# A gated convolution block on eight cores: block weights built by two wide instructions, and the last two pairs projected in plain fp32

## The edit

The taps of the 128 x 128 blocks are now laid out on the host place by place (zero where a block has no tap), so that VectorE builds each half of all blocks with one multiplication by a repeated identity, in place of 36 small ones; `zb` isn't cleared any more. In the start, several instructions of the five streams change places. For the last two pairs the output projection takes its two operands unsplit, in one plain fp32 product each; the high and low parts of these pairs are no longer made, the last pair's SiLU output goes to `xn`, and the end's streams are reordered.

```diff
+PLAIN = 2
-        wblk = sb("wblk", [128, G, KH * KW])
+        wblk = sb("wblk", [128, 2, G * 2 * ROWS * PH])
...
+        def s1_of(m):
+            last = xn[:, :].rearrange("p (r t j) -> p r t j", r=ROWS, t=PH)
+            return last if m == PAIRS - 1 else s1[:, :, :, :]
...
# GpSimd
-            nc.gpsimd.memset(zb[:, :, :, :], 0.0).then_inc(zeroed, 1)
...
             inverse_rms(2)
+            blocks_low(0)
             inverse_rms(3)
             block_low(0)
             normalise(3)
-            blocks_low(0)
+            blocks_low(1)
             block_low(1)
             inverse_rms(4)
             xn_low(3)
-            blocks_low(1)
...
             block_low(PAIRS)
-            s1_low(PAIRS - 2)
             z0_low(PAIRS - 3)
-            z0_low(PAIRS - 2)
# ScalarE: the start
             half_up(0, 0)
+            blocks_high(0)
+            xn_high(1)
             tanh(0, 1)
-            xn_high(1)
-            blocks_high(0)
             half_up(0, 1)
             tanh(1, 0)
+            half_up(1, 0)
+            block_high(0)
             xn_high(2)
-            block_high(0)
-            half_up(1, 0)
+            square(4)
+            blocks_high(1)
             tanh(1, 1)
             half_up(1, 1)
-            square(4)
-            blocks_high(1)
# ScalarE: the end
-            block_high(PAIRS)
             first_tap(PAIRS - 1)
             silu_block(PAIRS - 2, 0)
+            block_high(PAIRS)
             silu_block(PAIRS - 2, 1)
-            silu_taps(PAIRS - 2)
             silu_block(PAIRS - 2, 2)
             silu_block(PAIRS - 2, 3)
-            s1_high(PAIRS - 2)
+            silu_taps(PAIRS - 2)
...
             silu_taps(PAIRS - 1)
-            z0_high(PAIRS - 2)
-            s1_high(PAIRS - 1)
-            z0_high(PAIRS - 1)
# VectorE
-            def build_blocks(fi, dp, dj):
...
+            def build_blocks(dp):
+                dve.wait_ge(zeroed, 128 // Q + 1)
+                dve.wait_ge(weights_loaded, 16 * LOADS)
+                places = G * 2 * ROWS * PH
+                nc.vector.tensor_tensor(zb[:, dp, :, :].rearrange("p g (d c) -> p (g d) c", c=Q),
+                                        eye[:, :].unsqueeze(1).to_broadcast([128, places, Q]),
+                                        wblk[:, dp, :].unsqueeze(2).to_broadcast([128, places, Q]), ALU.mult
+                                        ).then_inc(built, 1)
...
-            build_blocks(0, 0, 0)
+            build_blocks(0)
             prepare_weights()
             mean_squares(2)
-            build_blocks(0, 0, 1)
+            build_blocks(1)
             normalise(0)
-            build_blocks(1, 0, 0)
             xn_low(0)
             mean_squares(3)
-            build_blocks(1, 0, 1)
             normalise(1)
-            build_blocks(0, 1, 0)
             gate0(0)
             xn_low(1)
             gate1(0)
             normalise(2)
-            build_blocks(0, 1, 1)
+            gate0(1)
             xn_low(2)
-            gate0(1)
-            build_blocks(1, 1, 0)
-            build_blocks(1, 1, 1)
+            mean_squares(4)
             gate1(1)
-            mean_squares(4)
             prepare_wout()
...
+            add_residual(PAIRS - 3, 0)
             tap(PAIRS - 1, 7)
-            add_residual(PAIRS - 3, 0)
             add_residual(PAIRS - 3, 1)
-            s1_low(PAIRS - 1)
             add_residual(PAIRS - 2, 0)
             add_residual(PAIRS - 2, 1)
-            z0_low(PAIRS - 1)
# TensorE, project_out
+                plain = m >= PAIRS - PLAIN
+                pe.wait_ge(*((z1_ready, m + 1) if plain else (s1_lo_ready, m + 1)))
...
+                if plain:
+                    nc.tensor.matmul(bank, wout[:, 1, :], s1_of(m)[:, r, :, :], start=True, stop=False)
+                    pe.wait_ge(z_moved[m % 2], Z_MOVES * (m // 2 + 1))
+                    nc.tensor.matmul(bank, wout[:, 0, :], z0[:, m % 2, PH * r:PH * (r + 1), :], start=False,
+                                     stop=True).then_inc(p_o_ready, 1)
+                    return
# TensorE, the start
             sum_squares(2)
+            project_b(0, 0)
             sum_squares(3)
-            project_b(0, 0)
+            project_b(0, 1)
             project_a(0, 0)
-            project_b(0, 1)
             project_a(0, 1)
```

More of the change, by code:

```diff
@@ L268, in _ @@
             spread_rinv(0)
+            send_rinv(1)
             gather_ms(2)
-            send_rinv(1)
             load(4)
@@ L472, in silu_taps @@
                 act.wait_ge(tap_done, len(TAPS) * (m + 1))
-                if m >= 1:
+                if m == PAIRS - 1:
+                    act.wait_ge(xn_lo_ready, FRONTS)
+                elif m >= 1:
                     act.wait_ge(s1_lo_ready, m)
-                nc.scalar.activation(s1[:, :, :, :], z1[:, :, :].rearrange("p r (j t) -> p r t j", t=PH),
+                nc.scalar.activation(s1_of(m), z1[:, :, :].rearrange("p r (j t) -> p r t j", t=PH),
                                      ACT.Silu, bias=bdw_sb[:, 1:2]).then_inc(z1_ready, 1)
@@ L494, in blocks_high @@
             def blocks_high(dp):
-                act.wait_ge(built, 4 * (dp + 1))
+                act.wait_ge(built, dp + 1)
                 nc.scalar.activation(block_hi[:, :, dp, :, :].rearrange("p g d m -> p g (d m)"), zb[:, dp, :, :],
@@ L591, in prepare_weights @@
                                         ).then_inc(win_ready, 1)
-            def blocks_zeroed():
-                dve.wait_ge(zeroed, 128 // Q + 2)
             def prepare_wout():
@@ L707, in _ @@
             mean_squares(0)
-            blocks_zeroed()
             mean_squares(1)
-            build_blocks(0, 0, 0)
+            build_blocks(0)
             prepare_weights()
             mean_squares(2)
-            build_blocks(0, 0, 1)
+            build_blocks(1)
             normalise(0)
-            build_blocks(1, 0, 0)
             xn_low(0)
             mean_squares(3)
-            build_blocks(1, 0, 1)
             normalise(1)
-            build_blocks(0, 1, 0)
             gate0(0)
@@ L843, in project_out @@
                     pe.wait_ge(wout_ready, 1)
-                pe.wait_ge(s1_lo_ready, m + 1)
+                plain = m >= PAIRS - PLAIN
+                pe.wait_ge(*((z1_ready, m + 1) if plain else (s1_lo_ready, m + 1)))
                 if n == TWO_OUT + 1:
@@ L916 @@
     for w in (w_dw, w_dw[:, :, ::-1]):
-        w = w.reshape(HB, 128, KH * KW)
-        turned.append({"w_dw": np.ascontiguousarray(w[1]),
-                       "w_blk": np.concatenate([w[0].reshape(Q, G, KH * KW)] * (ROWS * PH))})
+        w_blk = np.zeros((ROWS, PH, Q, 2, G, 2, ROWS, PH), np.float32)
+        for fi, ti, dp, dj, fo, to in np.ndindex(ROWS, PH, 2, 2, ROWS, PH):
+            kh, kw = ROWS * dp + fi - fo, PH * (dj - 1) + ti - to + KW - 1
+            if 0 <= kh < KH and 0 <= kw < KW:
+                w_blk[fi, ti, :, dp, :, dj, fo, to] = w[0].reshape(Q, G, KH, KW)[:, :, kh, kw]
+        turned.append({"w_dw": np.ascontiguousarray(w[1].reshape(128, KH * KW)),
+                       "w_blk": w_blk.reshape(128, 2, G * 2 * ROWS * PH)})
     shared = {
```

## The computation

```python
ms = jnp.mean(jnp.square(x), axis=1, keepdims=True)          # x: (4, 128, 128, 512) = B, C, F, T
y = x * jax.lax.rsqrt(ms + EPS) * g_norm[None, :, None, None]
ab = jnp.einsum('oc,bcft->boft', w_in, y) + b_in[...]        # w_in: (512, 128)
a, b = ab[:, :H], ab[:, H:]                                  # H = 256
y = a * jax.nn.sigmoid(b)
y = conv_general_dilated(y, w_dw, (1, 1), padding=[(1, 1), (2, 0)],
                         feature_group_count=H) + b_dw[...]  # depthwise, 3 x 3
y = jax.nn.silu(y)
out = jnp.einsum('co,boft->bcft', w_out, y) + b_out[...]     # w_out: (128, 256)
return x + out
```

## Where the time went without the edit

| what | before |
|---|---|
| time, median of 3 runs (us) | 537.16 (536.84 to 538.8) |
| time of the profiled execution (us) | 538.97 |
| its span on the slowest core (us) | 536.8 |
| spans of the eight cores (us) | 531.0 to 536.8 |
| granted TensorE clock, by core | 0.981 to 0.990 |
| busy share of PE, DVE, ACT, POOL | 92%, 91%, 79%, 79% |
| TensorE's busy time in 10:20, 20:30, 30:40 us | 2.38, 5.08, 8.18 us |
| in 480:500, 500:510, 510:520 us | 20.00, 10.00, 10.00 us |
| in 520:530, 530:537 us | 5.29, 3.53 us |
| granted clock in 510:520, 520:530, 530:537 us | 1.00, 0.83, 0.75 |

### One profiled run, no edit

One profiled execution on the slowest core, in us unless ns is written; L12 is line 12 of the kernel. 1 busy time (PEld: TensorE's weight loads), 2 busy tenths in 40 slices (PEclk: granted clock), 3 DMA queues, 4 the chain that ended last, 5 costly groups with the idle time before them and its releaser, 6 DMA issues.

```text
span 536.8 us, 8790 instructions; the slowest of 8 cores (531.0 to 536.8 us)
## 1 busy us (share of the span) xinstructions
PE 494.0 (92%) x2964; PEld 411.8 (77%) x2964; DVE 487.1 (91%) x524; ACT 426.5 (79%) x499; POOL 425.5 (79%) x202
## 2 busy tenths in 40 slices
PE   1466689999999999999999999999999999999976
PEld 0243578888888888888888888888888788888964
DVE  3469889999999999999999999999999899999973
ACT  3276578898888888888988888888898788888750
POOL 4336669988888899899888888988989798986550
PEclk9999799999999999999999999999999999999997
DMA  6653566677766777776676667777678866655441
GB/s 134 134 118 80 118 158 158 172 176 168 188 170 186 182 179 197 178 173 169 165 183 172 184 183 173 197 197 158 146 186 182 183 165 177 143 158 119 115 120 78
DMA packets 62575, 86.20 MB, mean 161 GB/s; under 512 B 15940, under 2 KB 49348, under 8 KB 62532
## 3 DMA queue, kind: packets, MB, share of 16 engines
q1 hardware_dynamic: 62532, 85.65, 64.7%
HBM read 34.50 MB, written 16.91 MB: 96 GB/s over the span
## 4 chain that ended last, share of the span: by engine, by line
PE 81%; POOL 3%; issue 2%; ACT 2%; POOLq 0%; DVE 0%; ACTq 0%
PE p_blk L833 31%; PE p_b L772 15%; PE p_a L772 15%; PE p_o L854 8%; PE p_o L851 7%; PE p_blk L785 3%; POOL z_lo L355 1%; POOL s_lo L347 1%; ACT z_hi L492 1%; PE p_a L833 1%; PE p_b L851 0%; POOL xn L324 0%; POOLq L87 0%; POOL xn_lo L331 0%; PE p_b L854 0%
## 5 line engine op out<-in xcount | busy, mean ns | idle before, releaser
L680 DVE SCALAR_TENSOR_TENSOR p_tap<-y,wdw,p_tap 128x1024 f32<-128x1024 f32 (+1 forms) x240 | 290.3, 1216 | 6.5 <-ACT p_tap L464 0.7
L833 PE MATMUL p_blk<-yb_hi,block_lo 128*128 128x256 f32 x488 | 138.4, 284 | 6.0 <-DVE ms_row L635 4.4
L833 PE MATMUL p_blk<-yb_hi,block_hi 128*128 128x256 f32 x488 | 138.0, 283 | 0.0
L833 PE MATMUL p_blk<-yb_lo,block_hi 128*128 128x256 f32 x488 | 137.9, 283 | 0.0
L355 POOL TENSOR_TENSOR z_lo<-z,z_hi 128x1024 fp32r<-128x1024 f32 x31 | 74.7, 2410 | 40.6 <-ACT z_hi L492 40.6
L833 PEld LDWEIGHTS p_blk<-yb_hi,block_lo 128*128 128x128 f32 x488 | 92.6, 190 | 12.6 <-issue 7.4
L421 ACT ACTIVATE sig<-p_b,bin_half 128x1024 f32<-128x1024 f32 (+1 forms) x66 | 72.6, 1100 | 36.9 <-PE p_b L772 36.8
L833 PEld LDWEIGHTS p_blk<-yb_hi,block_hi 128*128 128x128 f32 x488 | 92.6, 190 | 5.1
L833 PEld LDWEIGHTS p_blk<-yb_lo,block_hi 128*128 128x128 f32 x488 | 92.8, 190 | 0.0
L339 POOL TENSOR_TENSOR yb_lo<-yb,yb_hi 128x1024 fp32r<-128x1024 f32 x33 | 73.0, 2211 | 21.6 <-ACT yb_hi L441 21.6
L324 POOL TENSOR_TENSOR xn<-xr,rinv_b 128x1024 f32<-128x1024 f32 x30 | 72.4, 2414 | 13.1 <-DMA rinv_b<-rinv_dram 12.9
(11 more groups left out here) (90 smaller groups left out, 926.0 us busy)
## 6 DMA issues: line engine op xcount, KB each, us to landing
yb<-y SPq DMA_DIRECT2D x132, 128.0 KB, 3.6
xr<-x SPq DMA_DIRECT2D x32, 512.0 KB, 4.5
rinv_b<-rinv_dram SPq DMA_DIRECT2D x32, 512.0 KB, 5.3
z<-zb SPq DMA_DIRECT2D x128, 128.0 KB, 3.2
out<-xr SPq DMA_DIRECT2D x28, 512.0 KB, 3.1
out<-xr SPq DMA_DIRECT2D x8, 256.0 KB, 2.7
ms_sb<-ms_row SPq DMA_DIRECT2D x33, 4.0 KB
rinv_dram<-rinv SPq DMA_DIRECT2D x33, 4.0 KB, 3.2
```

Source lines behind the costliest of these rows:

```text
L680: last = nc.vector.scalar_tensor_tensor(out=after[:, r:r + n, :], in0=y1[:, at:at + n, kw:kw + T], scalar=wdw[:, kh * KW + kw:kh * KW + kw ...
L833: last = nc.tensor.matmul(conv_bank(n), w[:, g, dp, dj, :], v[:, (m + dp) % BLOCK_SLOTS, g, dj:dj + TB], start=i == 0, stop=i == len(todo) ...
```

## A guess before measuring

The prediction took TensorE to bound the middle and latencies the start and end: 537.2 - 3 (start) - 6.5 (end) = 527.7 us, predicted as 528 us, range 524 to 533.

## On the chip

Run time went down by 1.2%.

| what | before | after |
|---|---|---|
| median time (us) | 537.16 (535.94 to 541.04, 5 runs) | 532.95 (530.78 to 549.86, 5 runs) |
| ratio to before, 95% interval | | 0.9882 [0.9833, 0.9931] |
| profiled execution: time, longest span (us) | 538.97, 536.8 | 530.78, 529.0 |
| TensorE's granted clock, by core | 0.981 to 0.990 | 0.987 to 0.997 |

A forecast was written before the change was run, and what follows sets the result against it.

The forecast's parts named there:

- The end: Behind the last convolution: plain products need no split, so TensorE ends 7 us earlier; taken as 6.5 us.
- A plain product of 512 columns: Last two pairs' output projection: taken at 0.9 us each, between 0.32 and 1.28 us; eight take 7.2 us.
- The waits: At the end, splitting holds TensorE up: 3.60 us of issue, 2.39 us of GpSimd, later 1.24 us of VectorE.
- The order: At the end, the last tap, now behind a residual, ends near 520.1 us, early enough.
- The clock: At the end, TensorE keeps its full clock through eight plain products, which take 7.2 us without a gap.
- The start: Before the steady stretch: wide builds replace small ones and bring the start 3 us earlier.
- The first gate comes some 1.0 us earlier: At the start, 1.39 us of small builds leave VectorE's way; the chain of projections behind the gate comes earlier too.
- I count about 2 us: Ahead of unit 1's second gate 4.47 us of builds go; with its waits about 2 us of them count.
- What shifts the start of the steady stretch counts in full: Between start and end TensorE is busy for all of each 20 us window, so an earlier start counts in full.

## Review

### Why the prediction was right, and which of its steps missed

The main cause. The change takes 1.2% by its ratio (0.9882 [0.9833, 0.9931]; the medians went from 537.16 to 532.95 us), and it comes from the last two pairs' output projection: a plain product reads its operands as they are, so TensorE waits for no high and low parts at the end. From the last convolution to the end of the span the mean of the eight cores falls from 19.16 to 12.99 us, 6.17 of the 6.30 us by which the spans differ in the two profiles. With the new end and the old start the kernel took 530.55 us (ratio 0.9863 [0.9836, 0.9891]); with the new start and the old end 535.72 (0.9964). Over the runs that enter the ratios the mean of the cores' spans was 532.6 us before, 531.8 with the new start alone, 526.6 with the new end alone and 527.3 with both.

The end was forecast to give 6.5 us, from eight plain products that follow the third last pair without a wait, and came to 6.2. (That pair's products were taken to end at 519.3 us; in the trace the next one starts at 519.52, so the sum was 0.2 us too high.) Its terms:

- A plain product of 512 columns was priced at 0.9 us and takes 0.86, against 0.70 for three passes of fp32r. The 0.9 was chosen between bounds of 0.32 and 1.28 us from products of another shape, so that it came out within 0.04 us is in part luck. The Trainium skill, FP8 and Floating Point Precision, TensorE Precision Notes, counts four passes through the array for true fp32; four times this trace's 0.23 us for one pass of fp32r is 0.92, so the trace roughly agrees.
- The waits. That splitting holds TensorE up was right: on core 6 before, it stood still for 2.94 and 1.77 us in the last two pairs. What the forecast left out is why the first split came so late: all pairs share one buffer `z0_hi`, so that ScalarE could make the next high part only when TensorE had read the third last pair's, and GpSimd's low part came behind that. These are ScalarE's high part and TensorE's next product, core 6 before:

```profile
519.78 1.06 ACT L492 ACTIVATE z_hi<-z 128x1024 fp32r<-128x1024 f32 x1 [1.20 <-PE p_b L854]
...
523.31 0.79 PE L854 MATMUL p_o<-z_hi,wout_lo 128*128 128x512 f32 x1 [2.94 <-POOL z_lo L355]
```

- The order. With the new order but the split kept, the end took 20.86 us, 1.7 more than before: the order isn't the gain, the missing split is. That the last tap now stands behind a residual cost nothing after: on core 0 the SiLU behind it ended at 520.64 us, and the last pair's first product started at 522.06.
- The clock. "TensorE keeps its full clock" held: the eight plain products run at 0.86 us each to the last, where before the windows of the end show 0.83 and 0.75. Filling the old end's waits with unread products, which leaves the waits as they are, took it from 19.16 to 17.14 us. So of the gain 2.0 us is the clock. In that run the waits still part TensorE's real products by some 5.6 us more than their pitch (3.2, 1.9 and four times 0.1 us on core 0); without them, and with plain products dearer by 1.4 us (8 x 0.86 less 24 x 0.23), 17.14 becomes 12.9, where 12.99 was measured.

The start was forecast at 3 us. Alone it gave 1.9 us of time; with the new end, its lead of 1.37 us at the first tap had shrunk to 0.13 at the last convolution. A gate is VectorE's product of `a` and its sigmoid factor, two to a front; unit 1 is the second front. The steps that failed, in the order in which they were put:

- "The first gate comes some 1.0 us earlier" was read from one core, the latest in the profile before (28.30 us there). On the mean of eight cores the gate came at 26.83 us before and 26.82 after. It is some 0.9 us nearer to the first normalisation (8.12 against 7.22 us), but that one came 0.9 us later in this profile (19.60 against 18.71), behind a DMA; in the run with the new start alone it came at 18.91. Over the four profiles of kernels with either start the first gate came at 26.60 us with the old one and 26.58 with the new.
- "I count about 2 us" of the builds ahead of the second gate of unit 1 was too low: from the first gate to that one it took 16.66 us before and 13.60 after, 3.1 less.
- What stands behind that gate was taken as unchanged, and grew. From it to the first tap it took 2.32 us before and 4.02 after (3.7 in two other kernels with the new start), though one instruction fewer stood there. The two instructions that split the output weights went from 0.71 to 2.74 us, as they now run against a GpSimd subtraction. Moved forward to where GpSimd is idle, they took 0.71 us, and the tap followed the gate by 1.94 us; yet the first SiLU behind the taps came no earlier (61.56 us against 61.44). The Trainium skill, SBUF — State Buffer, Who interferes with whom, says that a VectorE instruction in a two-port mode, which a cast can enter, and a GpSimd instruction exclude each other, that one with two inputs in SBUF contends with a GpSimd instruction that reads SBUF, and that the first to issue has the shared ports for the whole instruction; the trace agrees: the cast that started at 41.33 us ended 0.14 us behind the subtraction of 40.74 to 43.14 us.
- "What shifts the start of the steady stretch counts in full" failed. The wide layout of the taps makes a tile 64 floats wide instead of 36 and moves every tile behind it. With that width alone changed, ten pairs of the steady stretch took 148.73 us instead of 148.37, as in every kernel with the new start (148.73 to 148.76; with the old one and the narrow tile 148.34 to 148.38). That is 0.036 us a pair, an estimated 1.1 us over 30 pairs. From the thirteenth to the 29th pair the lead fell by 1.40 us: on cores where TensorE never stood still there these 16 pairs took 236.6 to 236.7 us before and 237.2 to 237.4 after, so some 0.6 us of it goes with the tile. The rest goes on cores where TensorE idles: in these pairs it stood still for 0.0 to 3.4 us after (1.2 on the mean of the cores) and for 0.0 to 2.2 us before (0.6), mostly on other cores; no run here isolates why.

The predicted 528 us with its range of 524 to 533 thus holds the median of 532.95 us only just: the end was right in mechanism and size, the start was counted at 3 us where the run with the new start alone kept 1.9. Whether the new start adds anything to the new end stays open (0.9882 [0.9833, 0.9931] for both, 0.9863 [0.9836, 0.9891] for the end alone). With the old start and only the wider tile added to the new end the ratio was 0.9907 [0.9876, 0.9938]: what the start gains and what its tile costs may be of one size, and these intervals don't tell them apart.

### What to carry to other kernels

At the end of a kernel, where nothing is left to overlap, a product that is dearer by itself (0.86 us against 0.70) can win by taking the preparation of its operands out of the chain; here the waits that went gave back the clock as well, 2.0 of the 6.2 us. Where an engine is freed at the start, look at what its next instructions now run beside, and take such a stage from all cores, not from the slowest. A tile that only grows shifts the ones behind it: compare the steady period before and after a change that was meant to leave it alone.

### What the runs showed of the hardware

- TensorE's granted clock fell from 1.00 to 0.83 and 0.75, on the mean of a window, behind waits of 2.9 and 1.8 us at the end; from 524 to 526 and from 531 to 533 us it was 0.50, the lower of its two levels (1.2 GHz of 2.4). With products filling these waits it stayed at 1.00, and the time from the last convolution to the end, which had differed by 2.2 us between the cores, came to agree within 0.1 us.
- The same 256-column cast of VectorE took 0.28 us alone and 1.95 us beside a GpSimd subtraction.
- With tiles moved by a wider neighbour and no instruction changed, TensorE's output products started 0.7 to 1.0% further apart (24 of them 5.59 against 5.55 us, 5.97 against 5.91). Which tile's address does it, and by what mechanism, wasn't tried.
